# Low parts of the expert weights all on GpSimd, the hidden layer kept in PSUM, two chunks with plain float32 down products

## The chip, the cores and the metric

One Trainium2 chip, 8 cores, one program on all of them; there is no traffic between the cores. Core c takes batch entry c // 2 and half c % 2 of its sequence, 128 tokens. The metric is the device time in microseconds of the slowest core. The kernel before has a median of 74.31 us over 3 runs.

## The reference

`x` is (4, 256, 256). Two gated residual blocks follow each other:

```
x = x + tanh(g_xattn) * mamba(ctx_1024, z = layernorm(x))
x = x + tanh(g_ffn)   * moe(layernorm(x))
```

```
mamba: x_in = in_proj(ctx); u = silu(conv(x_in)); dt = softplus(...), B, C from u
       state = exp(dt * A) * state + dt * u * B      # scan over 256 tokens, 16 states per channel
       y = (sum over states of C * state + D * u) * silu(z)
moe:   w = softmax of the top 8 of 32 router logits, zero elsewhere
       h[t,e,i] = silu(x . w_gate[e,i]) * (x . w_up[e,i]) * w[t,e]    # 32 experts of 96 units
       out[t]   = sum over e, i of h[t,e,i] * w_down[e,:,i]
```

All is float32. The 32 x 96 = 3072 hidden units are dense work: every expert is computed for every token.

## The kernel before, in words

The program is written by hand: each of the five engines has its own queue of instructions in a fixed order, and semaphores join them. The code of GpSimd is under `@block.gpsimd` (line 306), ScalarE's under `@block.scalar`, VectorE's under `@block.vector`, TensorE's under `@block.tensor`.

**The scan** (about 18 to 39 us of the span). The 16 states are taken in pairs, a step s = 0 to 7. For a step, TensorE makes exponents (`both_exponents`, line 939) from `diagA`, a set of diagonal matrices that GpSimd builds (`diagonal`, line 328, two instructions a step); ScalarE takes their exp into `ET` (`hist_decay`, line 501) and makes the decays `dA` of the own half (`own_decay`, line 507); GpSimd multiplies `ET` by `duT` (`leave_both`, line 368); TensorE sums that to the state at the start of the half (`states`, line 954); VectorE makes the drives, scans and multiplies by C (`drive` 705, `scan` 717, `product` 726). Beside it z is normalised and gated: VectorE makes the shift `nm1` = -mean * rstd (line 742), ScalarE makes `zn` and the sigmoid in three instructions, and GpSimd the product `sz` (line 406).

**The experts** (from about 43 us). The hidden units are in 8 chunks of 384. For the gate and up products every float32 weight is split in two float16 parts: ScalarE writes the high part (`split_high`, line 518, a whole chunk at once), GpSimd the low part, weight minus high (`split_low(c, w)`, line 377, once for the gate, w = 0, and once for the up weights, w = 1). TensorE then needs 18 float16 products for `gate(c)` and 18 for `up(c)` (lines 1061 and 1068). ScalarE takes the silu of the gate from PSUM (`silu`, line 593), VectorE multiplies by the router weight (line 805) and by the up product (line 813, which writes `hh` in SBUF), then h is split as the weights are: `hidden_high(c)` on ScalarE (line 599) writes the high part to `hT`, VectorE the low part (line 825, from `hh` and `hT`). The down weights are split too: high on ScalarE (`split_high_down`, line 529), low on VectorE for chunks 1, 2 and 4 (line 798) and on GpSimd for chunks 3, 5, 6 and 7 (line 384). `down(c)` is 9 float16 products (line 1098); `down(0)` is 3 float32 products of the unsplit `hh` and `wd` (line 1085). TensorE's order is gate(0), up(0), gate(1), up(1), routing, and then gate(c+2), up(c+2), down(c) for c = 0 to 5, down(6), down(7). The split weights lie where the scan's buffers were: chunks 0 to 3 in `early`, 4 and 5 in `ET`, 6 and 7 in `X`; down parts in `diagA` (even chunks) and `dA` (odd ones).

The weights come by DMA from SyncE's queue in the order of use. The prediction's steps touch GpSimd's queue from line 386 on, ScalarE's from line 532 on, VectorE's lines 742 and 796 to 829, and TensorE's lines 979 to 1109.

Of the kernel before, what the change touches and what calls it, by code (L numbers as in the profile page):

```python
# [13 lines left out]
P = 128  # L14
# [29 lines left out]
ON_VECTOR = (1, 2, 4)  # L44
# [15 lines left out]
def build(nc, first, small, eye, later, dt_w, sel, xz, xr, w_gu, w_dn, out):  # L60
    with ExitStack() as stack:  # L61
# [30 lines left out]
        nm1 = sb("nm1", [P, H])  # L92
        zn = sb("zn", [P, H, T])
# [128 lines left out]
        def U(c):  # L222
# [85 lines left out]
        def _(pool):  # L308
# [93 lines left out]
            leave_both(6)
            leave_both(7)
# [3 lines left out]
            split_low(1, 0)  # L407
            split_low(1, 1)
            split_low(2, 0)
            split_low(2, 1)  # L410
            for c in range(3, 7):
# [9 lines left out]
        def _(act):  # L421
# [89 lines left out]
            def split_high(c):  # L511
# [659 lines left out]
```

## Time and profile before

| what | value |
|---|---|
| runs | 74.31, 74.46, 74.3 us; median 74.31 |
| profiled execution | 74.48 us; span of its slowest core 72.7 us, the cores 71.7 to 72.7 |
| busy in the span | PE 90%, GpSimd (POOL) 80%, VectorE (DVE) 77%, ScalarE (ACT) 72% |
| granted TensorE clock | 1.00 on core 0 |
| DMA | 10.65 MB, nearly all in the first half of the span |

The span runs from the first to the last instruction of a core; the execution's own time is 1.78 us longer than that of core 0, the slowest. Times in rows are microseconds from the span's start. A share of busy time is a mean over the two stages, which have different limits; what a wait costs is read from the stage it is in.

### The profile page before, as it was taken

The numbers are of one execution on the slowest core, as the hardware profiler recorded it, in microseconds if no ns is written. First come the engines' busy times: TensorE is split into PE (matmuls) and PEld (weight loads), VectorE is DVE, ScalarE is ACT, GpSimd is POOL, SyncE is SP. The second block draws the span as 40 slices with busy tenths as digits, with TensorE's granted clock in tenths as the row PEclk, the third lists the DMA queues.
The fourth block names the chain that finished last, engine by engine and source line by source line (L and its number), as shares of the span: only waits on it lengthen the run. The fifth ranks groups of instructions, "written<-read, shape, count | busy, mean of one in ns | idle before, by whom it ended". The sixth has DMA issues, their size and how long they took to land.

```text
span 72.7 us, 1678 instructions; the slowest of 8 cores (71.7 to 72.7 us)
## 1 busy us (share of the span) xinstructions
PE 65.2 (90%) x608; PEld 52.7 (73%) x610; DVE 55.8 (77%) x94; ACT 52.2 (72%) x109; POOL 58.5 (80%) x61
## 2 busy tenths in 40 slices
PE   5999889779999989999999969999999699999550
PEld 2348559457799969988993159998999599897430
DVE  4007953897999989999896565997879999998730
ACT  3348489879558999999999887919596966861100
POOL 2019933489999879996799999999999999999800
PEclk9999999999999999999999999999999999999999
DMA  0989999998999999999500000000000000000002
GB/s 8 205 173 247 298 338 291 341 297 330 307 352 335 335 392 318 341 338 299 199 17 0 0 0 0 0 9 0 0 0 0 0 9 0 0 9 0 0 0 72
DMA packets 2584, 10.65 MB, mean 146 GB/s; under 512 B 520, under 2 KB 1032, under 8 KB 2320
## 3 DMA queue, kind: packets, MB, share of 16 engines
q1 hardware_dynamic: 2432, 10.52, 46.0%
q8 instruction: 5, 0.08, 0.4%
q10 hardware_dynamic: 144, 0.02, 0.3%
q14 instruction: 3, 0.02, 0.2%
HBM read 10.41 MB, written 0.13 MB: 145 GB/s over the span
## 4 chain that ended last, share of the span: by engine, by line
POOL 44%; ACT 24%; PE 13%; DVE 8%; issue 4%; POOLq 3%; DVEq 0%; ACTq 0%
POOL early L377 13%; POOL X L377 12%; POOL ET L377 10%; ACT dA L507 8%; POOL dA L384 8%; PE ps L843 5%; ACT ET L501 4%; ACT early L518 3%; POOLq L61 3%; DVE ch L640 2%; DVE ch L644 2%; ACT L439 2%; PE ps L1098 2%; PE ps L857 2%; PE ps L954 1%
## 5 line engine op out<-in xcount | busy, mean ns | idle before, releaser
L377 POOL TENSOR_TENSOR early<-wgu,early 128x768 f16<-128x768 f32 x8 | 13.0, 1650 | 0.0
L328 POOL TENSOR_TENSOR diagA<-ident,Aneg 128x256 f32<-128x256 f32 x14 | 8.2, 612 | 4.1 <-DVE Aneg L632 4.1
L843 PE MATMUL ps<-zeros 128*128 128x512 bf16 x24 | 8.3, 465 | 1.0 <-POOL zeros L309 0.9
L507 ACT ACTIVATE dA<-dt,Aneg 128x127 f32<-128x127 f32 x28 | 8.9, 393 | 0.0
L717 DVE TENSOR_TENSOR_SCAN X<-dA,ps 128x512 f32<-128x512 f32 x7 | 8.5, 1215 | 0.3 <-ACT dA L507 0.2
L368 POOL TENSOR_TENSOR ET<-ET,duT 128x512 f32<-128x512 f32 x6 | 7.7, 1279 | 1.3 <-ACT ET L501 1.2
L377 POOL TENSOR_TENSOR X<-wgu,X 128x768 f16<-128x768 f32 x4 | 8.6, 2166 | 0.0
L954 PEld LDWEIGHTS ps<-Bh,ET 128*128 128x128 f32 x56 | 6.9, 191 | 1.1 <-issue 0.7
L954 PE MATMUL ps<-Bh,ET 128*128 128x1 f32 x56 | 7.1, 247 | 0.5 <-POOL ET L368 0.4
L825 DVE TENSOR_TENSOR hT<-softplus,hT 128x384 f16<-128x384 f32 x7 | 7.0, 997 | 0.4 <-ACT hT L599 0.4
L377 POOL TENSOR_TENSOR ET<-wgu,ET 128x768 f16<-128x768 f32 x4 | 7.2, 1824 | 0.0
L1061 PE MATMUL ps<-xhi,early 128*128 128x128 f16 x96 | 6.7, 219 | 0.3 <-ACT xhi L583 0.3
L593 ACT ACTIVATE softplus<-ps 128x384 f32<-128x384 f32 x8 | 3.8, 490 | 4.4 <-PE ps L1068 2.8
L939 PE MATMUL ps<-diagA,tail 128*128 128x256 f32 x24 | 6.5, 393 | 0.0
L1061 PEld LDWEIGHTS ps<-xhi,early 128*128 128x128 f16 x96 | 5.8, 98 | 0.7 <-issue 0.6
L843 PEld LDWEIGHTS ps<-zeros 128*128 128x128 bf16 x26 | 2.6, 114 | 4.6 <-issue 1.7
L518 ACT ACTIVATE early<-wgu 128x1536 f16<-128x1536 f32 x4 | 5.9, 1475 | 0.0
L384 POOL TENSOR_TENSOR dA<-wd,dA 128x768 f16<-128x768 f32 x3 | 5.9, 1960 | 0.0
L813 DVE TENSOR_TENSOR softplus<-ps,softplus 128x384 f32<-128x384 f32 x8 | 4.5, 558 | 1.3 <-PE ps L1085 0.7
L599 ACT ACTIVATE hT<-softplus 128x384 f16<-128x384 f32 x7 | 3.6, 517 | 2.5 <-PE ps L1098 1.6
L705 DVE TENSOR_TENSOR ps<-du,ps 128x512 f32<-128x512 f32 x7 | 4.8, 692 | 0.7
L1098 PE MATMUL ps<-dA,hT 128*128 128x256 f16 x36 | 4.6, 272 | 0.8 <-POOL dA L384 0.8
(156 smaller groups left out, 166.0 us busy)
## 6 DMA issues: line engine op xcount, KB each, us to landing
wgu<-w_gu SPq DMA_DIRECT2D x8, 768.0 KB, 18.5
wd<-w_dn SPq DMA_DIRECT2D x2, 1536.0 KB, 20.6
pk<-first SPq DMA_DIRECT2D x1, 257.5 KB, 3.6
xzs<-xz SPq DMA_DIRECT2D x1, 256.0 KB, 5.0
pk<-later SPq DMA_DIRECT2D x1, 193.0 KB, 5.0
xrs<-xr SPq DMA_DIRECT2D x1, 128.0 KB, 16.2
out<-softplus SPq DMA_DIRECT2D x1, 128.0 KB, 1.7
ident<-eye SPq DMA_DIRECT2D x1, 64.0 KB, 3.6
```

The source lines that it names most:

```text
L328: nc.gpsimd.tensor_tensor(diagA[:, h, i:i + PAIR, :], ident[:, :].unsqueeze(1).to_broadcast([P, PAIR, P]), Aneg[:, h * NS + PAIR * s:h * N ...
L368: nc.gpsimd.tensor_tensor(ET[:, s - 1, :, :, :], ET[:, s - 1, :, :, :], duT[:, :].rearrange("p (h d) -> p h d", h=H).unsqueeze(2).to_broad ...
L377: nc.gpsimd.tensor_tensor(lo.rearrange("p k c -> p (k c)"), wgu[:, c, w, :, :].rearrange("p k c -> p (k c)"), hi.rearrange("p k c -> p (k ...
L384: nc.gpsimd.tensor_tensor(wd_parts(c)[:, 1, :, :], wd[:, c * CM:(c + 1) * CM, :], wd_parts(c)[:, 0, :, :], ALU.subtract).then_inc(pool_low, 1)
L507: ins = nc.scalar.activation(dA[:, n - PAIR, h, 1:], dt[:, h, T + 1:], ACT.Exp, scale=Aneg[:, h * NS + n:h * NS + n + 1])
L518: nc.scalar.activation(slot(c)[:, 0, :, :, :].rearrange("p w k c -> p (w k c)"), wgu[:, c, :, :, :].rearrange("p w k c -> p (w k c)"), ACT ...
L717: nc.vector.tensor_tensor_scan(X[:, n, :, :].rearrange("p k h t -> p (k h t)"), dA[:, n, :, :].rearrange("p k h t -> p (k h t)"), drives(s ...
L825: nc.vector.tensor_tensor(hT[:, c % 2, 1, :], hh[:, c % 2, :], hT[:, c % 2, 0, :], ALU.subtract).then_inc(hT_low, 1)
L843: ins = mm(ps[:, bank, :], zeros[:, :].to_broadcast([P, P]), zeros[:, :].to_broadcast([P, 512]), start=True, stop=True, skip_group_check=True)
L939: return mm(args(s)[:, h * PAIR * P:(h + 1) * PAIR * P], tail[:, h, :], diagA[:, h, i:i + PAIR, :].rearrange("p k d -> p (k d)"), start=Tr ...
L954: ins = mm(drives(s)[:, j * T:j * T + 1], ET[:, s - 1, h, k, :], Bh[:, n:n + 1], start=False, stop=True, skip_group_check=True)
L1061: mm(bank[:, units], part[:, a, w, k, units], xhi[:, k, :], start=(k == 0 and a == 0 and i == 0), stop=False, skip_group_check=True)
```

## The change

- **h in PSUM.** For chunks 2 to 7 VectorE writes h back over the up product in its PSUM bank, and both halves of h are made from there; `up(c+3)`, which uses the bank next, waits for the low part of h(c). For chunks 0 and 1 h goes to SBUF.
- **Two chunks with float32 downs.** `down(1)` is like `down(0)`; chunk 1's down weights and h are no longer split (`WHOLE = 2`).
- **All low parts on GpSimd.** VectorE's three splits of down weights (chunks 1, 2, 4) are gone; GpSimd makes chunks 2 to 7.
- **Diagonals early.** The diagonals of steps 5 and 6 move from GpSimd's scan part to its prologue, ahead of and between `one_plus`.
- **Low parts in halves in the scan.** Chunks 0 and 1 are split in pieces of half the size, seven of the eight ahead of `sz`; ScalarE writes the high parts of chunks 0, 1 and 2 in halves.
- **z's shift on ScalarE.** VectorE makes `minus` = -mean early; ScalarE multiplies it by rstd, in two instructions of 128x1. The instruction of line 742 is gone from VectorE's scan.
- **Order.** On TensorE `both_exponents(3)` goes ahead of `states(1)`. On ScalarE steps 2 and 3's own decays go ahead of `hist_decay(2)`, and the expert stage's splits are in another order.

```diff
-ON_VECTOR = (1, 2, 4)
+WHOLE = 2
...
             pool.wait_ge(A_ready, 1)
-            for s in range(1, 5):
+            for s in range(1, 6):
                 diagonals(s)
+            diagonal(6, 0)
             one_plus(0)
             one_plus(1)
+            diagonal(6, 1)
...
+            def split_low_half(c, w, k):
+
+                pool.wait_ge(high_done, 2 * c + w + 1)
+                nc.gpsimd.tensor_tensor(slot(c)[:, 1, w, k, :], wgu[:, c, w, k, :], slot(c)[:, 0, w, k, :],
                                         ALU.subtract).then_inc((low_gate, low_up)[w], 1)
...
+            for h in range(H):
+                nc.scalar.activation(nm1[:, h:h + 1], minus[:, h:h + 1], ACT.Identity,
+                                     scale=rs1[:, h:h + 1]).then_inc(z_shift, 1)
...
             def hidden_high(c):
                 act.wait_ge(h_done, c + 1)
-                if c >= 3:
+                if c >= WHOLE + 2:
                     act.wait_ge(down_done, c - 1)
-                nc.scalar.activation(hT[:, c % 2, 0, :], hh[:, c % 2, :], ACT.Copy).then_inc(hT_kept, 1)
+                nc.scalar.activation(hT[:, c % 2, 0, :], U(c), ACT.Copy).then_inc(hT_kept, 1)
...
+            dve.wait_ge(z_mean, H)
+            nc.vector.tensor_scalar(minus[:, :], mv1[:, :, 0], -1.0, None, ALU.mult).then_inc(z_minus, 1)
...
             drive(2)
-            dve.wait_ge(z_rstd, 1)
-            nc.vector.scalar_tensor_tensor(nm1[:, :], mv1[:, :, 0], -1.0, rs1[:, :], ALU.mult, ALU.mult).then_inc(z_shift, 1)
...
-            def split_low_down(c):
-                dve.wait_ge(high_down, c)
-                nc.vector.tensor_tensor(wd_parts(c)[:, 1, :, :], wd[:, c * CM:(c + 1) * CM, :], wd_parts(c)[:, 0, :, :],
-                                        ALU.subtract).then_inc(vector_low, 1)
...
-                if c == 2:
-                    dve.wait_ge(down_done, 1)
-                elif c > 2:
-                    dve.wait_ge(hT_kept, c - 2)
-                nc.vector.tensor_tensor(hh[:, c % 2, :], U(c), sg[:, c % 2, :], ALU.mult).then_inc(h_done, 1)
+                nc.vector.tensor_tensor(hh[:, c, :] if c < WHOLE else U(c), U(c), sg[:, c % 2, :], ALU.mult).then_inc(h_done, 1)
...
-                nc.vector.tensor_tensor(hT[:, c % 2, 1, :], hh[:, c % 2, :], hT[:, c % 2, 0, :],
+                dve.wait_ge(hT_kept, c - WHOLE + 1)
+                nc.vector.tensor_tensor(hT[:, c % 2, 1, :], U(c), hT[:, c % 2, 0, :],
                                         ALU.subtract).then_inc(hT_low, 1)
...
             def up(c):
-                if c >= SUMS:
+                if c >= SUMS + WHOLE:
+                    pe.wait_ge(hT_low, c - SUMS - WHOLE + 1)
+                elif c >= SUMS:
                     pe.wait_ge(h_done, c - SUMS + 1)
...
             def down(c):
 
-                if c == 0:
-                    pe.wait_ge(h_done, 1)
+                if c < WHOLE:
+                    pe.wait_ge(h_done, c + 1)
                     pe.wait_ge(wd_in[0], 16)
                     for i in range(CM):
-                        ins = mm(O, hh[:, 0, i * P:(i + 1) * P], wd[:, i, :], start=False, stop=True,
+                        ins = mm(O, hh[:, c, i * P:(i + 1) * P], wd[:, c * CM + i, :], start=False, stop=True,
```

GpSimd's queue in the scan, before (`diagA` is a diagonal, `ET<-ET,duT` is `leave_both`, `early<-wgu,early` a low part; line 406 makes `sz`):

```order
L368 TENSOR_TENSOR ET<-ET,duT 128x512
L328 TENSOR_TENSOR diagA<-ident,Aneg 128x256 x2
L368 TENSOR_TENSOR ET<-ET,duT 128x512
L328 TENSOR_TENSOR diagA<-ident,Aneg 128x256 x2
L368 TENSOR_TENSOR ET<-ET,duT 128x512
L377 TENSOR_TENSOR early<-wgu,early 128x768
L368 TENSOR_TENSOR ET<-ET,duT 128x512
L377 TENSOR_TENSOR early<-wgu,early 128x768
L368 TENSOR_TENSOR ET<-ET,duT 128x512 x2
L406 TENSOR_TENSOR sz<-zn,ez 128x256
L377 TENSOR_TENSOR early<-wgu,early 128x768 x6
```

The same place in the changed kernel:

```order
L370 TENSOR_TENSOR ET<-ET,duT 128x512
L387 TENSOR_TENSOR early<-wgu,early 128x384
L370 TENSOR_TENSOR ET<-ET,duT 128x512
L387 TENSOR_TENSOR early<-wgu,early 128x384 x2
L370 TENSOR_TENSOR ET<-ET,duT 128x512
L387 TENSOR_TENSOR early<-wgu,early 128x384
L370 TENSOR_TENSOR ET<-ET,duT 128x512
L387 TENSOR_TENSOR early<-wgu,early 128x384 x2
L370 TENSOR_TENSOR ET<-ET,duT 128x512
L417 TENSOR_TENSOR sz<-zn,ez 128x256
L387 TENSOR_TENSOR early<-wgu,early 128x384
L379 TENSOR_TENSOR early<-wgu,early 128x768 x4
```

Four diagonals have left the scan, seven half pieces stand there in place of two whole ones, and one half piece is left behind `sz`.

TensorE's queue at the start of the scan, before (`ps<-bc,selT` is `b_rows(1)`, `ps<-Bh,ET` is `states(1)`, the rows of line 939 are `both_exponents`, lines 989 and 993 start the sum Y):

```order
L939 MATMUL ps<-diagA,tail 128x256 x2
L908 MATMUL ps<-bc,selT 128x128 x4
L954 MATMUL ps<-Bh,ET 128x1 x4
L989 MATMUL ps<-zeros 128x256
L993 MATMUL ps<-diagD,u 128x128 x2
L939 MATMUL ps<-diagA,tail 128x256 x2
L954 MATMUL ps<-Bh,ET 128x1 x4
```

and now:

```order
L951 MATMUL ps<-diagA,tail 128x256 x2
L920 MATMUL ps<-bc,selT 128x128 x4
L951 MATMUL ps<-diagA,tail 128x256 x2
L966 MATMUL ps<-Bh,ET 128x1 x4
L1002 MATMUL ps<-zeros 128x256
L1006 MATMUL ps<-diagD,u 128x128 x2
L966 MATMUL ps<-Bh,ET 128x1 x4
```

The exponents of step 3 have moved ahead of the states of step 1.

VectorE's queue in the expert stage, before (from `weighted(2)` on; `softplus` is the buffer that holds `sg` and `hh`):

```order
L805 TENSOR_TENSOR softplus<-softplus,ps 128x384
L813 TENSOR_TENSOR softplus<-ps,softplus 128x384
L825 TENSOR_TENSOR hT<-softplus,hT 128x384
L798 TENSOR_TENSOR diagA<-wd,diagA 128x768
L805 TENSOR_TENSOR softplus<-softplus,ps 128x384
L813 TENSOR_TENSOR softplus<-ps,softplus 128x384
L825 TENSOR_TENSOR hT<-softplus,hT 128x384
```

and, from `weighted(3)` on, now:

```order
L825 TENSOR_TENSOR softplus<-softplus,ps 128x384
L829 TENSOR_TENSOR ps<-ps,softplus 128x384
L840 TENSOR_TENSOR hT<-ps,hT 128x384
L825 TENSOR_TENSOR softplus<-softplus,ps 128x384
L829 TENSOR_TENSOR ps<-ps,softplus 128x384
L840 TENSOR_TENSOR hT<-ps,hT 128x384
```

The split of down weights is gone, and each of the three that are left has at most one input in SBUF.

## Rows read from the trace of the kernel before

**Rows 1.** The page's chain that ended last, share of the span by engine.

```profile
POOL 44%; ACT 24%; PE 13%; DVE 8%; issue 4%; POOLq 3%; DVEq 0%; ACTq 0%
```

**Rows 2.** The chain in order of time: start, us, what; its GpSimd part begins and VectorE ends it.

```profile
35.07 0.72 POOL sz L406
...
70.09 0.48 DVE softplus L833
```

**Rows 3.** Timeline of GpSimd, 45 to 69 us: start, us, engine, line, operation.

```profile
45.38 1.65 POOL L377 TENSOR_TENSOR ET<-wgu,ET 128x768 f16<-128x768 f32 x1
46.99 2.37 POOL L377 TENSOR_TENSOR ET<-wgu,ET 128x768 f16<-128x768 f32 x1
...
52.53 1.96 POOL L377 TENSOR_TENSOR X<-wgu,X 128x768 f16<-128x768 f32 x1
54.45 2.37 POOL L377 TENSOR_TENSOR X<-wgu,X 128x768 f16<-128x768 f32 x1
56.78 1.97 POOL L384 TENSOR_TENSOR dA<-wd,dA 128x768 f16<-128x768 f32 x1
...
66.81 1.95 POOL L384 TENSOR_TENSOR dA<-wd,dA 128x768 f16<-128x768 f32 x1
```

**Rows 4.** Timeline of VectorE in the expert stage, 45 to 57 us.

```profile
45.91 1.93 DVE L798 TENSOR_TENSOR dA<-wd,dA 128x768 f16<-128x768 f32 x1
...
53.37 1.95 DVE L798 TENSOR_TENSOR diagA<-wd,diagA 128x768 f16<-128x768 f32 x1 [0.38 <-ACT diagA L529]
...
56.34 0.90 DVE L825 TENSOR_TENSOR hT<-softplus,hT 128x384 f16<-128x384 f32 x1
```

**Rows 5.** Timeline of TensorE in the expert stage.

```profile
42.88 0.83 PE L1061 MATMUL ps<-xhi,early 128*128 128x128 f16 x12 [0.35 <-ACT xhi L583]
...
49.56 1.51 PE L1085 MATMUL ps<-wd,softplus 128*128 128x256 f32 x6
...
57.30 0.50 PE L1098 MATMUL ps<-diagA,hT 128*128 128x256 f16 x3 [0.57 <-DVE hT L825]
57.63 0.83 PE L1061 MATMUL ps<-xhi,ET 128*128 128x128 f16 x12
...
59.65 1.15 PE L1098 MATMUL ps<-dA,hT 128*128 128x256 f16 x9
60.63 0.83 PE L1061 MATMUL ps<-xhi,X 128*128 128x128 f16 x12
```

**Rows 6.** Timeline of VectorE in the scan.

```profile
20.59 0.96 DVE L742 SCALAR_TENSOR_TENSOR nm<-mv,rs 128x2 f32<-128x2 f32 x1
21.47 1.21 DVE L717 TENSOR_TENSOR_SCAN X<-dA,ps 128x512 f32<-128x512 f32 x1
...
26.88 1.22 DVE L717 TENSOR_TENSOR_SCAN X<-dA,ps 128x512 f32<-128x512 f32 x1 [0.23 <-ACT dA L507]
```

**Rows 7.** Timeline of TensorE at the start of the scan.

```profile
19.54 1.05 PE L954 MATMUL ps<-Bh,ET 128*128 128x1 f32 x8 [0.15 <-DVE ps L705]
...
21.01 1.03 PE L939 MATMUL ps<-diagA,tail 128*128 128x256 f32 x4
```

**Rows 8.** Timeline of ScalarE: a step of the scan, and the high part of chunk 2.

```profile
22.07 0.60 ACT L501 ACTIVATE ET<-ps 128x512 f32<-128x512 f32 x1 [1.12 <-PE ps L939]
...
36.06 1.47 ACT L518 ACTIVATE early<-wgu 128x1536 f16<-128x1536 f32 x1
```

**Rows 9.** Groups by line and shape: count, busy us, mean ns of one, idle before.

```profile
L328 POOL TENSOR_TENSOR diagA<-ident,Aneg 128x256 f32<-128x256 f32 x14 | 8.2, 612 | 4.1 <-DVE Aneg L632 4.1
...
L368 POOL TENSOR_TENSOR ET<-ET,duT 128x512 f32<-128x512 f32 x6 | 7.7, 1279 | 1.3 <-ACT ET L501 1.2
...
L529 ACT ACTIVATE dA<-wd 128x768 f16<-128x768 f32 x4 | 3.3, 830 | 0.0
...
L360 POOL TENSOR_TENSOR ET<-ET,duT 128x256 f32<-128x256 f32 x2 | 1.4, 726 | 0.1
...
L318 POOL TENSOR_SCALAR softplus<-softplus 128x256 f32<-128x256 f32 x2 | 0.8, 404 | 2.3 <-ACT softplus L442 2.3
```

More of the change, by code:

```diff
@@ L389, in _ @@
                                     c2("D").unsqueeze(2).to_broadcast([P, H, P]), ALU.mult).then_inc(diagD_ready, 1)
-            diagonal(5, 0)
+            diagonal(7, 0)
             pool.wait_ge(duT_kept, 1)
             leave_first()
-            diagonal(5, 1)
+            diagonal(7, 1)
             leave_both(2)
-            diagonals(6)
+            split_low_half(0, 0, 0)
             leave_both(3)
-            diagonals(7)
+            split_low_half(0, 0, 1)
             leave_both(4)
-            split_low(0, 0)
+            split_low_half(0, 1, 0)
+            split_low_half(0, 1, 1)
             leave_both(5)
-            split_low(0, 1)
+            split_low_half(1, 0, 0)
             leave_both(6)
+            split_low_half(1, 0, 1)
+            split_low_half(1, 1, 0)
             leave_both(7)
@@ L406, in _ @@
             nc.gpsimd.tensor_tensor(sz[:, :, :], zn[:, :, :], ez[:, :, :], ALU.mult).then_inc(sz_ready, 1)
[L407 to L411, printed above, removed]
+            split_low_half(1, 1, 1)
+            for c in range(2, 6):
                 split_low(c, 0)
                 split_low(c, 1)
+            split_low(6, 0)
+            split_low(6, 1)
+            split_low_down(2)
             split_low_down(3)
+            split_low_down(4)
             split_low(7, 0)
@@ L519, in split_high, with split_high_half @@
                                      wgu[:, c, :, :, :].rearrange("p w k c -> p (w k c)"),
+                                     ACT.Copy).then_inc(high_done, 2)
+            def split_high_half(c, w):
+                act.wait_ge(gu_in[c], 16)
+                nc.scalar.activation(slot(c)[:, 0, w, :, :].rearrange("p k c -> p (k c)"),
+                                     wgu[:, c, w, :, :].rearrange("p k c -> p (k c)"),
                                      ACT.Copy).then_inc(high_done, 1)
@@ L545, in _ @@
             own_decay(7)
+            split_high_half(1, 0)
             hist_decay(5)
@@ L568, in _ @@
             own_decay(15)
-            split_high(2)
+            split_high_half(2, 0)
+            split_high_half(2, 1)
             act.wait_ge(tg_ready, 1)
@@ L604, in _ @@
             nc.scalar.activation(x2[:, :], xp, ACT.Copy).then_inc(x2_kept, 1)
+            split_high(6)
             silu(2)
-            split_high(6)
-            hidden_high(1)
             silu(3)
-            split_high_down(2)
             hidden_high(2)
             split_high_down(3)
+            split_high_down(4)
             silu(4)
+            hidden_high(3)
             split_high(7)
-            hidden_high(3)
-            split_high_down(4)
             silu(5)
@@ L986, in _ @@
             b_rows(1)
+            both_exponents(3)
             states(1)
@@ L994, in _ @@
                    skip_group_check=True)
-            both_exponents(3)
             for s in range(1, STEPS):
@@ L1088, in down @@
                     return
-                pe.wait_ge(hT_kept, c)
-                if c in ON_VECTOR:
-                    pe.wait_ge(vector_low, ON_VECTOR.index(c) + 1)
-                else:
-                    pe.wait_ge(pool_low, c - sum(v < c for v in ON_VECTOR))
+                pe.wait_ge(hT_kept, c - WHOLE + 1)
+                pe.wait_ge(low_down, c - WHOLE + 1)
                 for a in range(2):
                     if a:
-                        pe.wait_ge(hT_low, c)
+                        pe.wait_ge(hT_low, c - WHOLE + 1)
                     for i, b in ((i, b) for i in range(CM) for b in range(2 - a)):
```

52 lines of the change are left out of this document (26 added, 26 removed).

## The prediction

> **What bounds the kernel now.** Read first the chain that ended last: GpSimd has 44% of it, ScalarE 24%, TensorE 13% [rows 1]. So TensorE, busiest at 90%, does not set the end. In order of time, the chain's GpSimd part begins with `sz`, which ends at 35.07 + 0.72 = 35.79, and VectorE's last instruction starts at 70.09 [rows 2]. Between them GpSimd's timeline is a row of splits without a gap, up to 66.81 + 1.95 = 68.76 [rows 3]. They are 18 pieces of 128x768: fourteen low parts of gate and up weights, four of down weights. They take 32.97 us.
>
> Next, look at how long one piece is. The first starts 1.61 us before the next, and the others should look like it, for all have 768 elements. Yet some take 2.37, 1.96 or 1.97 [rows 3]. Beside them stand VectorE's rows [rows 4]. VectorE's split at 45.91 lasts until 47.84; GpSimd's piece that starts at 46.99 is the one with 2.37. The split at 53.37 lasts until 55.32, and the piece from 54.45 has 2.37. The subtraction at 56.34 lasts until 57.24, and the piece from 56.78 has 1.97. In all three the VectorE instruction takes both inputs from SBUF (line 798 or 825). It seems to wait for the running piece, then to run while the next piece waits: 0.7 us lost for a split, 0.3 for a subtraction. Eighteen pieces of 1.61 would be 28.98, so such losses are worth 3.99 us.
>
> Where the product of line 813 overlaps a piece (one input in PSUM), nothing is lost. The Trainium skill, "SBUF — State Buffer", section "Who interferes with whom", says that a VectorE instruction with two SBUF inputs and a GpSimd one that reads SBUF exclude each other for a whole instruction, and one with at most one SBUF input does not contend outside its two-port modes; by that rule the 3.99 us goes entirely, by the rows alone something between nothing and all of it may stay.
>
> **The change, part by part.**
>
> *The expert stage on GpSimd.* VectorE's three splits go, and the six subtractions that are left read h from PSUM, so none has two SBUF inputs. I take 1.61 for each piece; the other end is what each place costs today: 1.61 in `early`, (52.53 - 45.38) / 4 = 1.79 in `ET`, (56.78 - 52.53) / 2 = 2.13 in `X`, and 1.93 for a down piece (1.97 less the overlap of 0.04) [rows 3]. I take the low end because the piece at 45.38 goes from `wgu` to `ET` in 1.65 and its neighbour of the same shape in 2.37: place does not explain that, VectorE's row does. Behind `sz` there are now a half piece and 18 whole ones (chunks 2 to 7 gate and up: 12, downs of chunks 2 to 7: 6). The first whole one waits for the high part of chunk 2, which ScalarE begins at 36.06 today [rows 8]; I take 35.8 (below) and a half of 0.83 [rows 9], so GpSimd starts at about 36.7. It ends at 36.7 + 18 x 1.61 = 65.7, three us earlier than now, with two pieces' worth of work taken over from VectorE.
>
> *The expert stage on TensorE.* With GpSimd that early, TensorE's own work becomes the limit. From rows 5: gate(0) starts at 42.88 and down(0) at 49.56, which is 6.68. The three float32 products take 1.51 to the end of the last. A gate and an up take 59.65 - 57.63 = 2.02. Nine float16 products take 60.63 - 59.65 = 0.98 to the next block, or 1.15 to the end of the last; with the same overlap the float32 ones take 1.34 to the next block. So without any wait: 6.68 + 1.34 + 2.02 (chunk 3) + 1.34 (down(1), float32 now: 0.36 more than nine float16 ones) + 4 x (2.02 + 0.98) (chunks 4 to 7 with downs 2 to 5) + 0.98 + 1.15 + 0.04 to VectorE's last instruction = 25.55. Today it is 70.09 - 42.88 = 27.21. The stage gets 1.66 shorter. GpSimd's last piece must be there when down(7) starts, 24.4 after gate(0), at about 66.9; it is, by 1.0 us after the 0.15 that TensorE takes to react. It would set the end again from (66.75 - 36.7) / 18 = 1.67 a piece.
>
> *What is late next there.* `up(c+3)` waits for VectorE's low part of h(c) in place of `h_done`. That low part is queued behind `weighted(c+1)`, which needs `up(c+1)`; a gate, an up and a down of TensorE (3.0 us) lie between that and `up(c+3)`. A product and a subtraction of VectorE, at no more than 0.9 each [rows 4], are done by then. `hidden_high(7)` waits for down(5); its copy (between half of a down split's 0.83 and the whole, [rows 9]) and a subtraction of up to 0.9 take 1.3 to 1.7, and down(6) with six products of down(7) gives 1.6. That is the tightest place, from 0.3 us to spare to 0.1 short. ScalarE has one split of down weights less, and VectorE three: at no cost.
>
> *The scan.* VectorE's instruction of line 742 goes: it held scan(1) from 20.59 to 21.47 [rows 6], for two elements, by a GpSimd piece again. But scan(1) also needs `states(1)`, and that now stands behind `both_exponents(3)`. States now run from 19.54 for 1.05, and such a pair of exponents takes 1.03, or 0.9 to the next block [rows 7]; moved ahead it puts the end of `states(1)` at 21.2 to 21.4. What the one gives back, the other takes: scan(1) starts at 21.2 to 21.5, against 21.47. What the move buys is on ScalarE: its wait of 1.12 for the exponents of step 3 [rows 8] goes. ScalarE is on the chain until `sz`, and VectorE waits for it by 0.23 at scan(3) [rows 6]. With over a us in hand ScalarE stays ahead, so the scan is VectorE's alone. I take 0.4 for this wait and one more like it late in the scan, where z's three instructions delay the decays: gate(0) at 42.5. Bounds: nothing, and 0.4 with the whole of 21.47 - 20.59 = 0.88.
>
> ScalarE also gets two shifts of one column. Each costs something between nothing and the 0.60 of an exp of 512 columns [rows 8]; I take 0.2. A high part in halves costs 2 x 0.83 - 1.47 = 0.2 more, for three chunks: 1.0 in all, against idle time of 1.12 and more. The end of its scan part moves from 36.06 to about 35.8. The z chain, and `sz`, come no later.
>
> GpSimd in the scan: four diagonals leave (4 x 0.61); they now stand where it waits 2.3 us for `one_plus` [rows 9], and cost nothing there. Seven halves replace two whole pieces. A half costs between 1.65 / 2 = 0.83 and, by `leave_both` with 1279 for 512 elements and 726 for 256 [rows 9], a fixed 0.17 more, 0.9. That is 6.3 against 3.3: three us come, 2.4 go, and I take it as even. A `leave_both` can be held by one or two halves where a whole piece held it before. If the diagonals' new place did cost, it would be up to 4 x 0.61 - 2.3 = 0.1.
>
> *Sum.* 0.4 + 1.66 = 2.06 off the profiled execution of 74.48 gives 72.42. That execution lies 0.17 above the median of 74.31; against the median the forecast is **72.3 us**.
>
> **The rivals.**
>
> 1. *The collisions stay for the six subtractions or the down pieces.* The pieces of line 384 all show 1.95 to 1.97 [rows 3], never 1.65, so it is not shown that they can do better. Then GpSimd ends 6 x 0.32 = 1.9 later, at 67.6, and sets the end: 67.6 + 0.15 + 1.15 + 0.04 = 69.0 against 70.09, so 74.31 - 1.1 = 73.2. Against it: one subtraction stands beside each of these pieces. The Trainium skill, "GPSIMD Engine Reference", section "Engine selection", advises against two-input elementwise work on GpSimd, about twice as slow as VectorE; by that, the two pieces taken over would be better left on VectorE, and in this rival alone that would tell.
>
> 2. *TensorE's chain of h gets waits.* Today there is one of 0.57 for the low part of h [rows 5]. If five of the six split downs wait 0.3 each through the new order (copy from PSUM, then subtraction, with ScalarE's splits between them), 1.5 us are lost: 73.8.
>
> 3. *Slower: the length of a piece is a matter of its place.* If 1.79, 2.13 and 1.93 belong to `ET`, `X` and the down buffers, the work moved to GpSimd makes the end worse: 4 x 1.61 + 4 x 1.79 + 4 x 2.13 + 6 x 1.93 = 33.7, from 36.7 to 70.4, and with 1.34 behind it the last instruction starts at 71.7, 1.6 later than now: 75.9. It decides from (68.76 - 36.7) / 18 = 1.78 a piece. Against it: 1.65 and 2.37 in the same place.
>
> 4. *The scan gives nothing or loses.* ScalarE's added 1.0 us falls where VectorE waits for decays late in the scan; 0.4 lost in place of 0.4 won: 73.1. And the other way, if scan(1) starts as early as 20.6: 71.5.
>
> **How the numbers follow.** The forecast gets 0.62; rival 1 0.14; rival 2 0.10; rival 3 0.04; rival 4 0.07; 0.03 for something that I don't see. The range from 71.6 to 73.4 takes in the forecast, rival 1, most of rival 4 and the lower bound of the scan (0.7 less); rivals 2 and 3 and the unseen stay out. Faster by over 0.2% (about what a measurement of this kernel can tell from no change) is all but rival 3 and a part of the unseen: 0.94; within it 0.02; slower 0.04.
>
> **What would show it.** Right: every piece of 768 on GpSimd at 1.65, down pieces too; GpSimd ends by 66 us; TensorE's rows from gate(0) on have no idle time of note and take 25.6 us to VectorE's last instruction; TensorE, not GpSimd, has the largest share of the chain's last 25 us; scan(1) starts near 21.4 and VectorE waits for no decay. Wrong: down pieces at 1.95; waits before line 1110 on `hT`; a start of gate(0) later than 42.9; a last wait of TensorE for a low part.

## The result, and the profile after

The changed kernel has a median of 71.98 us (71.9 to 72.08, four executions); the kernel before, on the same chip, 74.35 us. The ratio is 0.968, with a 95% interval from 0.966 to 0.970. The forecast was 72.3 us. One execution each of the kernel before (75.93 us), of `whole_3` (81.89) and of `decays_behind` (80.91), with cores of one die at a granted clock of 0.82 to 0.93, is left out of every comparison below. The profiled execution took 72.08 us; its cores have spans of 69.5 to 70.3 us at a granted clock of 0.997 to 1.00.

The page of the profile after: busy time, and the chain that ended last by engine.

```profile
PE 64.3 (92%) x605; PEld 53.3 (76%) x607; DVE 46.2 (66%) x90; ACT 51.5 (73%) x112; POOL 58.3 (83%) x67
PE 55%; ACT 29%; DVE 8%; issue 4%; POOL 0%; ACTq 0%; DVEq 0%; POOLq 0%
```

GpSimd has gone from 44% of the chain [rows 1] to nothing, although its busy share has risen. TensorE has 55%. Its timeline in the expert stage (core 0, as in all fences unless another core is named):

```profile
41.92 0.83 PE L1076 MATMUL ps<-xhi,early 128*128 128x128 f16 x12 [0.35 <-ACT xhi L609]
...
48.59 1.51 PE L1100 MATMUL ps<-wd,softplus 128*128 128x256 f32 x6
...
51.95 1.51 PE L1100 MATMUL ps<-wd,softplus 128*128 128x256 f32 x6
53.30 0.83 PE L1076 MATMUL ps<-xhi,ET 128*128 128x128 f16 x12
...
66.26 1.15 PE L1110 MATMUL ps<-dA,hT 128*128 128x256 f16 x9
```

After the wait of 0.35 ahead of gate(0), no row of this view up to 66.26 notes idle time. Before there was one of 0.57 for the low part of h [rows 5], and the last down waited 0.77 for GpSimd's last piece; that wait set the end:

```profile
68.91 1.14 PE L1098 MATMUL ps<-dA,hT 128*128 128x256 f16 x9 [0.77 <-POOL dA L384]
```

In the changed kernel the two float32 downs start 3.36 apart, which is the 2.02 + 1.34 of the prediction.

GpSimd behind `sz`:

```profile
34.34 0.73 POOL L417 TENSOR_TENSOR sz<-zn,ez 128x256 f32<-128x256 f32 x1 [0.58 <-ACT ez L591]
35.03 0.92 POOL L387 TENSOR_TENSOR early<-wgu,early 128x384 f16<-128x384 f32 x1
36.31 6.45 POOL L379 TENSOR_TENSOR early<-wgu,early 128x768 f16<-128x768 f32 x4 [0.36 <-ACT early L536]
42.73 6.46 POOL L379 TENSOR_TENSOR ET<-wgu,ET 128x768 f16<-128x768 f32 x4
49.15 3.25 POOL L379 TENSOR_TENSOR X<-wgu,X 128x768 f16<-128x768 f32 x2
52.35 1.65 POOL L392 TENSOR_TENSOR diagA<-wd,diagA 128x768 f16<-128x768 f32 x1
...
62.17 1.65 POOL L392 TENSOR_TENSOR diagA<-wd,diagA 128x768 f16<-128x768 f32 x1 [0.15 <-ACT diagA L547]
63.78 1.65 POOL L392 TENSOR_TENSOR dA<-wd,dA 128x768 f16<-128x768 f32 x1
```

Every piece takes 1.65, or 1.61 to the next start, in `ET`, `X` and `dA` too, where some pieces took 1.96 to 2.37 [rows 3]. Eighteen pieces end at 65.43, and down(7), which needs the last of them, starts at 66.26.

VectorE, from the first scan of the own half to the end:

```profile
20.95 1.22 DVE L744 TENSOR_TENSOR_SCAN X<-dA,ps 128x512 f32<-128x512 f32 x1 [0.55 <-PE ps L966]
...
26.05 1.21 DVE L744 TENSOR_TENSOR_SCAN X<-dA,ps 128x512 f32<-128x512 f32 x1
...
33.70 1.21 DVE L744 TENSOR_TENSOR_SCAN X<-dA,ps 128x512 f32<-128x512 f32 x1
...
52.80 0.55 DVE L840 TENSOR_TENSOR hT<-ps,hT 128x384 f16<-128x384 f32 x1
...
66.13 0.56 DVE L840 TENSOR_TENSOR hT<-ps,hT 128x384 f16<-128x384 f32 x1 [0.43 <-ACT hT L625]
67.44 0.48 DVE L845 SCALAR_TENSOR_TENSOR softplus<-ps,tg,x 128x256 f32<-128x256 f32 x1 [0.76 <-PE ps L1110]
```

The subtraction takes 0.55 where it took 0.90 [rows 4]. scan(1) now waits for its states; scan(3), which waited 0.23 for a decay [rows 6], waits for nothing.

Starts on VectorE and TensorE divide the time. The first mark is VectorE's second full scan, at 17.67 before and 17.39 after on core 0. It lies between 16.7 and 17.7 from core to core in both profiles, so those 0.28 us are not the change's. All cores give the rows below, which are core 0's, within 0.05.

| from, to | before | after | difference | forecast |
|---|---|---|---|---|
| second full scan to scan(1) | 3.80 | 3.56 | -0.24 | 0 |
| scan(1) to scan(7) | 15.18 | 14.68 | -0.50 | -0.4 |
| scan(7) to gate(0) | 6.23 | 6.29 | +0.06 | 0 |
| gate(0) to VectorE's last | 27.21 | 25.52 | -1.69 | -1.66 |
| sum | 52.42 | 50.05 | -2.37 | -2.06 |

In the experiments "the scan" means the first two rows (18.98 before, 18.24 after), and "the tail" is the time from VectorE's `bn_stats` of x to its last instruction: 29.91 before, 28.28 after. Ratios are to the kernel before, in executions on the same chip.

### The profile page after: what moved, and what is told of

It reads as the page before. It is cut to its first block, busy times and chain, and to the rows that moved or that the text cites. A ratio compares the mean times of both kernels' runs of the same rounds, so it can differ in the third digit from the quotient of the medians.

```text
span 70.2 us, 1694 instructions; the slowest of 8 cores (69.5 to 70.3 us)
## 1 busy us (share of the span) xinstructions
PE 64.3 (92%) x605; PEld 53.3 (76%) x607; DVE 46.2 (66%) x90; ACT 51.5 (73%) x112; POOL 58.3 (83%) x67
## 4 chain that ended last, share of the span: by engine, by line
PE 55%; ACT 29%; DVE 8%; issue 4%; POOL 0%; ACTq 0%; DVEq 0%; POOLq 0%
PE ps L1076 15%; ACT dA L519 8%; PE ps L1110 8%; PE ps L1083 8%; PE ps L855 6%; PE ps L951 4%; PE ps L1100 4%; ACT early L536 3%; PE ps L966 3%; ACT ET L513 2%; DVE ch L664 2%; DVE ch L668 2%; ACT ET L530 2%; ACT early L530 2%; ACT L451 2%
## 5 line engine op out<-in xcount | busy, mean ns | idle before, releaser
L825 DVE TENSOR_TENSOR softplus<-softplus,ps 128x384 f32<-128x384 f32 x8 | 4.4, 552 | 8.8 <-ACT softplus L619 7.1
L387 POOL TENSOR_TENSOR early<-wgu,early 128x384 f16<-128x384 f32 x8 | 7.2, 916 | 0.0
L379 POOL TENSOR_TENSOR early<-wgu,early 128x768 f16<-128x768 f32 x4 | 6.5, 1646 | 0.4 <-ACT early L536 0.4
L379 POOL TENSOR_TENSOR X<-wgu,X 128x768 f16<-128x768 f32 x4 | 6.5, 1650 | 0.0
L379 POOL TENSOR_TENSOR ET<-wgu,ET 128x768 f16<-128x768 f32 x4 | 6.5, 1658 | 0.0
L392 POOL TENSOR_TENSOR diagA<-wd,diagA 128x768 f16<-128x768 f32 x3 | 5.0, 1652 | 0.1
L976 PE MATMUL ps<-ident,X 128*128 128x128 f32 x32 | 5.0, 277 | 0.0
L753 DVE TENSOR_TENSOR X<-X,ps 128x512 f32<-128x512 f32 (+1 forms) x8 | 4.9, 617 | 0.2
L392 POOL TENSOR_TENSOR dA<-wd,dA 128x768 f16<-128x768 f32 x3 | 5.0, 1651 | 0.0
```

What stands on the lines that cost most here:

```text
L379: nc.gpsimd.tensor_tensor(lo.rearrange("p k c -> p (k c)"), wgu[:, c, w, :, :].rearrange("p k c -> p (k c)"), hi.rearrange("p k c -> p (k ...
L387: nc.gpsimd.tensor_tensor(slot(c)[:, 1, w, k, :], wgu[:, c, w, k, :], slot(c)[:, 0, w, k, :], ALU.subtract).then_inc((low_gate, low_up)[w], 1)
```

## The experiments

The theory: the low parts of h read PSUM, so nothing stops GpSimd's pieces, and TensorE's own work sets the tail; in the scan, the order of the exponents and the room on GpSimd take VectorE's waits away. The rivals: the tail got shorter because work moved between engines; and one part of the scan's edits does it all.

**h in SBUF again** (`h_in_sbuf`), in a buffer of three places, so that nothing else waits longer.

```diff
-                nc.scalar.activation(hT[:, c % 2, 0, :], U(c), ACT.Copy).then_inc(hT_kept, 1)
+                nc.scalar.activation(hT[:, c % 2, 0, :], hh[:, c % 3, :], ACT.Copy).then_inc(hT_kept, 1)
...
-                nc.vector.tensor_tensor(hh[:, c, :] if c < WHOLE else U(c), U(c), sg[:, c % 2, :], ALU.mult).then_inc(h_done, 1)
+                if c in (3, 4):
+                    dve.wait_ge(down_done, c - 2)
+                nc.vector.tensor_tensor(hh[:, c % 3, :], U(c), sg[:, c % 2, :], ALU.mult).then_inc(h_done, 1)
...
-                nc.vector.tensor_tensor(hT[:, c % 2, 1, :], U(c), hT[:, c % 2, 0, :],
+                nc.vector.tensor_tensor(hT[:, c % 2, 1, :], hh[:, c % 3, :], hT[:, c % 2, 0, :],
```

> The changed kernel with one thing undone: h of chunks 2 to 7 goes to SBUF again (three slots, so that no new wait arises), and ScalarE's copy and VectorE's subtraction read it there; up(c+3) still waits for the low part. Theory (two engines exclude each other): the subtraction has two SBUF inputs again, each of the five that run while GpSimd is busy makes one GpSimd piece some 0.33 us longer (1.96 in place of 1.65). GpSimd ends 5 x 0.33 = 1.65 later than its 65.4, at 67.1, past the 66.1 at which TensorE can wait for it no longer: 0.9 us slower than the changed kernel, 72.9, ratio to the kernel before 0.980; pieces in the trace at 1.96. Rival (h in PSUM changes only waits, the pieces got shorter because VectorE's splits left): pieces stay at 1.65, 72.0, ratio 0.968.

Measured: two of six executions took 73.2 us, ratio 0.984 [0.981, 0.988]: 1.2 slower than the changed kernel, where the theory had 0.9. The tail is 29.34. In the other four, 78.7 to 79.6 us, one or two cores lagged by about six. The profile is of one of these four. First its core 0, which is like all undisturbed ones, GpSimd and then VectorE:

```profile
53.95 1.97 POOL L392 TENSOR_TENSOR dA<-wd,dA 128x768 f16<-128x768 f32 x1
55.88 1.65 POOL L392 TENSOR_TENSOR diagA<-wd,diagA 128x768 f16<-128x768 f32 x1
57.48 3.89 POOL L379 TENSOR_TENSOR X<-wgu,X 128x768 f16<-128x768 f32 x2
```

```profile
52.79 1.62 DVE L842 TENSOR_TENSOR hT<-softplus,hT 128x384 f16<-128x384 f32 x1
...
56.15 1.78 DVE L842 TENSOR_TENSOR hT<-softplus,hT 128x384 f16<-128x384 f32 x1
...
65.14 2.24 DVE L842 TENSOR_TENSOR hT<-softplus,hT 128x384 f16<-128x384 f32 x2
```

The subtraction lasts from 52.79, through the rest of the running piece, until 54.41, and the piece issued at 53.95 gets 0.32 longer. The theory had five such losses; there are four, 1.28 in all, and less the wait of 0.15 that they use up they put GpSimd's last piece 1.09 later (64.87 instead of 63.78). The tail is 1.06 longer, but TensorE's last wait is not for that piece, as the theory had it. It is one of 0.88 for the low part of h(6), ahead of the last three products of down(6) at 66.98: that subtraction, the first of the two in the row at 65.14, starts as in the changed kernel and ends at 66.93, after GpSimd's last piece (66.51). So a collision costs both engines, and here the end was set through VectorE's side of it. Then core 3 of the same execution, VectorE, GpSimd and TensorE:

```profile
52.50 8.00 DVE L842 TENSOR_TENSOR hT<-softplus,hT 128x384 f16<-128x384 f32 x1
```

```profile
52.04 1.66 POOL L392 TENSOR_TENSOR diagA<-wd,diagA 128x768 f16<-128x768 f32 x1
53.64 1.66 POOL L392 TENSOR_TENSOR dA<-wd,dA 128x768 f16<-128x768 f32 x1
55.25 1.66 POOL L392 TENSOR_TENSOR diagA<-wd,diagA 128x768 f16<-128x768 f32 x1
56.84 3.25 POOL L379 TENSOR_TENSOR X<-wgu,X 128x768 f16<-128x768 f32 x2
65.05 1.64 POOL L392 TENSOR_TENSOR dA<-wd,dA 128x768 f16<-128x768 f32 x1 [4.96 <-ACT dA L547]
```

```profile
60.56 0.82 PE L1112 MATMUL ps<-diagA,hT 128*128 128x256 f16 x3 [4.72 <-DVE hT L842]
61.17 1.49 PE L1078 MATMUL ps<-xhi,ET 128*128 128x128 f16 x12
```

Here VectorE's instruction did not get in between the pieces: the running one and the four behind it took no longer than alone, and it ended 0.4 after the last of them, 8.00 us long. TensorE waited 4.72 for it, and its next twelve products took 1.49 rather than 0.83: with no product since 55.84, the granted clock fell from 1.00 between 58 and 59 us, was 0.50, the lower of its two levels (1.2 and 2.4 GHz), from 59 to 65, and 1.00 again from 66 on. A gate, an up and a down took 5.09 (61.17 to 66.26) instead of 2.99. That the other three executions of 78.7 to 79.6 us hold the same stall is not shown. The kernel before, with its subtractions in SBUF too, had no such execution beside these (74.2 to 74.8 us in eleven).

**h in PSUM alone, in the kernel before** (`before_h_in_psum`).

```diff
-                nc.vector.tensor_tensor(hh[:, c % 2, :], U(c), sg[:, c % 2, :], ALU.mult).then_inc(h_done, 1)
+                nc.vector.tensor_tensor(hh[:, 0, :] if c == 0 else U(c), U(c), sg[:, c % 2, :], ALU.mult).then_inc(h_done, 1)
...
-                nc.vector.tensor_tensor(hT[:, c % 2, 1, :], hh[:, c % 2, :], hT[:, c % 2, 0, :],
+                nc.vector.tensor_tensor(hT[:, c % 2, 1, :], U(c), hT[:, c % 2, 0, :],
...
-                if c >= SUMS:
+                if c >= SUMS + 1:
+                    pe.wait_ge(hT_low, c - SUMS)
+                elif c >= SUMS:
```

> The kernel before with one thing done: h of chunks 1 to 7 stays in PSUM, up(c+3) waits for its low part; VectorE keeps its three splits of down weights. Theory: the seven subtractions no longer collide, three splits do (0.72 each, 2.16 of the 3.99 us); GpSimd ends 1.8 earlier, at 66.9, and TensorE's own work (25.2 us from gate(0), which has one float32 down only) ends at about the same time: 1.7 to 1.8 us faster than before, 72.6, ratio 0.976. Rival 1 (the splits cause the loss, the subtractions little): 0.5 faster at most, 73.8. Rival 2 (the later release of the up bank makes TensorE wait): slower than 73.

Measured: 72.48 us, ratio 0.975 [0.972, 0.978]. The scan is unchanged (3.80 and 15.18), the tail is 27.99, shorter than in the changed kernel. VectorE's splits still collide (GpSimd, core 4):

```profile
45.13 7.19 POOL L377 TENSOR_TENSOR ET<-wgu,ET 128x768 f16<-128x768 f32 x4
52.28 3.98 POOL L377 TENSOR_TENSOR X<-wgu,X 128x768 f16<-128x768 f32 x2
56.22 1.64 POOL L384 TENSOR_TENSOR dA<-wd,dA 128x768 f16<-128x768 f32 x1
```

The four pieces in `ET` take 7.19 where the changed kernel has 6.46, one loss of 0.73; the down piece next to a subtraction takes 1.64. This one edit is worth 1.9 of the 2.4 us. It keeps the old order of ScalarE's expert stage, and gate(0) to VectorE's last takes 25.29, against 25.15 with the new order in `mix` below, which has the same single float32 down: the new order, which no run undoes by itself, and what else differs there are worth at most 0.14 in this stage.

**Two low parts on VectorE again** (`two_downs_on_vector`): down chunks 2 and 4, in the changed kernel.

```diff
+ON_VECTOR = (2, 4)
...
-            split_low_down(2)
...
-            split_low_down(4)
```

> The changed kernel with the low parts of chunks 2 and 4's down weights back on VectorE. Theory: GpSimd gets 3.2 us less work and 2 x 0.72 of collisions, so it ends 1.8 earlier than 65.4; TensorE, which is the bound, sees nothing: 72.0, ratio 0.968, no change from the changed kernel. Rival (moving the work to GpSimd is itself a gain, because VectorE's splits delay the chain of h): 0.5 slower or more, 72.5. Pieces of 2.37 beside the two splits are expected by both.

Measured: 72.11 us, ratio 0.969 [0.967, 0.972], tail 28.27: no difference. GpSimd did not end 1.8 earlier, as expected, but at 65.51: it waits 2.18 for a high part of ScalarE. Moving these parts to GpSimd bought nothing once h was in PSUM.

**A third float32 down** (`whole_3`).

```diff
-WHOLE = 2
+WHOLE = 3
...
-            split_low_down(2)
             split_low_down(3)
```

> The changed kernel with a third chunk of float32 down products (chunk 2): GpSimd has one piece less (1.61), TensorE 0.36 more. Theory (TensorE is the bound from gate(0) to the end): 0.36 slower, 72.35, ratio 0.973. Rival (GpSimd is still the bound, or a tie): same or up to 1 us faster, 71.0 to 72.0.

Measured: 72.39 us, ratio 0.973 [0.971, 0.976], tail 28.64. A chunk of float32 downs costs 0.36, the difference of 1.51 and 1.15 in TensorE's rows, in full, although GpSimd has a piece less. That shows that TensorE sets the tail.

**z's shift on VectorE again** (`shift_on_vector`).

```diff
-            for h in range(H):
-                nc.scalar.activation(nm1[:, h:h + 1], minus[:, h:h + 1], ACT.Identity,
-                                     scale=rs1[:, h:h + 1]).then_inc(z_shift, 1)
...
+            nc.vector.scalar_tensor_tensor(nm1[:, :], mv1[:, :, 0], -1.0, rs1[:, :], ALU.mult, ALU.mult).then_inc(z_shift, 1)
```

> The changed kernel with z's shift back on VectorE, as one instruction of 128x2 with two SBUF inputs between drive(2) and scan(1); ScalarE's two instructions and the early minus are gone. Theory (VectorE bounds the scan, and this instruction waits for the GpSimd piece beside it): it is issued at 20.39 while leave_both(2) runs until 21.25, so scan(1) starts at 21.3 instead of 20.94; 0.35 slower than the changed kernel, 72.3, ratio 0.973. Rival (VectorE waits for states(1) until 20.94 anyway, so the instruction hides there, and ScalarE is 0.4 freer): same or 0.1 to 0.3 faster, 71.7 to 72.0.

Measured: 72.27 us, ratio 0.971 [0.970, 0.973]. scan(1) comes 0.26 later (3.81), `sz` 0.37 earlier, and scan(7) to gate(0) takes 6.24; the rest is unchanged.

**The exponents of step 3 behind the states again** (`exponents_behind`).

```diff
-            both_exponents(3)
             states(1)
...
+            both_exponents(3)
```

> The changed kernel with both_exponents(3) back behind the start of Y. Theory: scan(1) starts 0.5 earlier, at 20.4, but ScalarE gets the exponents of step 3 at 21.4 instead of 20.0 and runs late by 0.3 to 1.0 until the end of the scan, where its decays have 0.2 in hand; the scan ends 0.1 to 0.6 later: 72.4, ratio 0.973. Rival (the scan is VectorE's alone): 0.5 faster, 71.5, ratio 0.961.

Measured: 73.41 us (73.32 to 73.45), ratio 0.987 [0.985, 0.988]: a miss by 1.0. In the profiled execution six of eight cores behave as expected and need 0.43 more than in the changed kernel: scan(1) starts 3.05 behind the second full scan, 0.50 earlier, but scan(1) to scan(7) takes 15.46, since VectorE waits 0.50 for a decay at scan(2) and ScalarE 1.25 for the exponents, and the tail is 28.43. The other two set the time. Windows of core 4, then of core 0, with PEclk the granted clock:

```profile
32.00:36.00 4.00, 3.84 (x32) 3.49 (x32) 3.65 (x6) 3.97 (x12) 3.45 (x4) 0.90 0.85 296
36.00:42.00 6.00, 5.91 (x32) 3.59 (x30) 3.01 (x8) 4.71 (x8) 5.66 (x4) 0.79 0.00 1
```

```profile
32.00:36.00 4.00, 3.84 (x36) 3.47 (x35) 3.66 (x5) 3.97 (x13) 3.49 (x5) 1.00 0.88 332
36.00:42.00 6.00, 5.44 (x34) 2.96 (x33) 4.00 (x9) 5.66 (x8) 5.64 (x5) 1.00 0.03 12
```

On core 4 the clock falls while TensorE is as busy as on core 0 (3.84 of 4.00; in the changed kernel's core 0 it is 3.96), and in finer windows it is 1.00 up to 35.0 us, 0.66 from 35.0 to 35.5, and 0.50, the lower of the two levels, from 35.5 to 38.5; up to 35.0 TensorE was busy nearly throughout, and between 35.0 and 35.5 for 0.36. Counted from the second full scan, `bn_stats` is 1.6 later than on core 0. One to three cores had it in each of the four executions, not always the same. Why on those is open.

**Own decays of steps 2 and 3 behind `hist_decay(2)` again** (`decays_behind`).

```diff
+            hist_decay(2)
             own_decay(2)
             own_decay(3)
-            hist_decay(2)
```

> The changed kernel with the own decays of steps 2 and 3 back behind hist_decay(2) on ScalarE. Theory: ScalarE's wait of 0.7 before hist_decay(2) comes back, but it waits 0.7 for exponents later (at 23.6) in the changed kernel, which swallows it: no change, 72.0, ratio 0.968. Rival (that order is what made the scan shorter): 0.3 to 0.7 slower, 72.3 to 72.7.

Measured: 72.1 us, ratio 0.969 [0.967, 0.970]. No difference.

**The diagonals back in the scan** (`diagonals_late`), and then **the diagonals early, alone, in the kernel before** (`before_diagonals`), which is the same edit the other way round.

```diff
-            for s in range(1, 6):
+            for s in range(1, 5):
...
             leave_both(2)
+            diagonals(6)
...
             leave_both(3)
+            diagonals(7)
```

> The changed kernel with the diagonals of steps 5 and 6 back in GpSimd's scan part (steps 5: around leave_first, 6 and 7: after leave_both(2) and (3)); the halves stay. Theory: GpSimd gets 2.4 us more in a stretch in which it has 0.6 us free before sz, so its multiplications of ET and sz come up to 1.8 later, and the states of the late steps hold the scan: 0.7 to 1.7 slower, 73.2, ratio 0.984; GpSimd's pieces behind sz end as much later. Rival (the diagonals' place does not matter): 72.0.

> The kernel before with one part of the change alone: the diagonals of step 5 and of step 6 in GpSimd's prologue, those of step 7 around leave_first, none behind it. TensorE's order, VectorE's instruction of line 742 and the expert stage stay. Theory A (the diagonals' place is worth its 2.4 us of GpSimd only where GpSimd is late for VectorE): before, VectorE waits at two scans for 0.23 and about 0.2 in all and GpSimd's last states wait 0.35; sz waits for ScalarE (0.43) all the same, so sz comes at most 0.3 earlier: 74.0 to 74.3 us, ratio 0.995 to 0.999, though with the other order of the change the same place is worth 1.77. The low parts behind sz start no earlier. Theory B (the diagonals are the main thing in the scan, whatever the order): scan(1) to scan(7) falls from 15.18 to 14.7 and sz comes 0.5 or more earlier: 73.8 us or less, ratio below 0.993.

Measured: `diagonals_late` takes 73.75 us, ratio 0.991 [0.990, 0.993]: 1.77 slower than the changed kernel, more than expected. scan(1) to scan(7) takes 16.15. VectorE there:

```profile
29.02 1.22 DVE L744 TENSOR_TENSOR_SCAN X<-dA,ps 128x512 f32<-128x512 f32 x1 [0.34 <-PE ps L966]
...
32.00 1.22 DVE L744 TENSOR_TENSOR_SCAN X<-dA,ps 128x512 f32<-128x512 f32 x1 [0.31 <-PE ps L966]
...
35.16 1.22 DVE L744 TENSOR_TENSOR_SCAN X<-dA,ps 128x512 f32<-128x512 f32 x1 [0.52 <-ACT dA L519]
```

VectorE waits for states, which wait 0.81 for GpSimd at 27.89, and once for a decay. But `before_diagonals` takes 74.4 us, ratio 1.000 [0.999, 1.001]; its scan and tail are those of before. GpSimd in it:

```profile
22.00 1.28 POOL L370 TENSOR_TENSOR ET<-ET,duT 128x512 f32<-128x512 f32 x1 [1.28 <-ACT ET L501]
25.01 1.27 POOL L370 TENSOR_TENSOR ET<-ET,duT 128x512 f32<-128x512 f32 x1 [1.73 <-ACT ET L501]
```

The room that the diagonals leave turns into waits of 1.28 and 1.73 for ScalarE. The place is worth nothing by itself, and 1.8 where low parts fill the room. Late diagonals with fewer low parts ahead of `sz` were not tried, so it stays open whether the change needs both.

**Whole pieces in the scan** (`whole_pieces`), ScalarE's halves kept.

```diff
             leave_both(2)
-            split_low_half(0, 0, 0)
             leave_both(3)
-            split_low_half(0, 0, 1)
+            split_low(0, 0)
             leave_both(4)
-            split_low_half(0, 1, 0)
-            split_low_half(0, 1, 1)
+            split_low(0, 1)
             leave_both(5)
-            split_low_half(1, 0, 0)
+            split_low(1, 0)
...
-            split_low_half(1, 1, 1)
+            split_low(1, 1)
```

> The changed kernel with GpSimd's low parts of chunks 0 and 1 in whole pieces again: (0, gate) behind leave_both(3), (0, up) behind leave_both(4), (1, gate) behind leave_both(5), (1, up) behind sz; ScalarE's high parts stay in halves. Theory A (the halves buy nothing): a whole piece of 1.65 takes the place of two halves of 0.92, so GpSimd's work gets 0.2 shorter a pair; leave_both(4), (5) and (6) end at about 26.2, 29.0 and 31.9 instead of 25.7, 28.7 and 30.7, and the states that need them start at 26.35, 29.18 and 31.88: just in time. Scan unchanged (14.68 from scan(1) to scan(7)), three whole pieces ahead of sz instead of three and a half, so GpSimd ends 0.7 later, at about 66.1, where TensorE needs the last piece for down(7) at about 66: 71.9 to 72.2 us, ratio 0.967 to 0.971. Theory B (the halves are what keeps the scan fed): leave_both(6) comes too late for states(6), VectorE waits 0.3 or more at scan(6) and the wait shows at bn_stats: 72.4 us or more, ratio 0.973.

Measured: 72.1 us, ratio 0.970 [0.968, 0.971]; scan 3.55 and 14.67, tail 28.28, `sz` as early. GpSimd's last piece ends at 65.57 on the cores that start like core 0 above, 0.14 later than in the changed kernel, where 0.7 was expected. On GpSimd, halves bought nothing.

**The best parts together** (`mix`): the changed kernel with one float32 chunk and the low down parts of chunks 1, 2 and 4 on VectorE. **And z's shift on GpSimd** (`mix_shift`), one instruction in its prologue.

```diff
-WHOLE = 2
+WHOLE = 1
+ON_VECTOR = (1, 2, 4)
...
```

> The changed kernel with one chunk of float32 downs instead of two, and the low parts of chunks 1, 2 and 4's down weights on VectorE as in the kernel before (h stays in PSUM). Theory (TensorE is the bound behind gate(0), GpSimd has room once h is in PSUM): TensorE has 0.36 less to do; GpSimd has two pieces less and three collisions of 0.72 more, 1.1 less in sum: 0.36 faster than the changed kernel, 71.6, ratio 0.963. Rival (VectorE's 1.9 us splits delay the chain of h, first before weighted(0)): 72.0 or more.

> As mix, and z's shift is made by one GpSimd instruction of 128x2 where GpSimd waits for dt (0.36 us wait at 13.5), so ScalarE's two go and VectorE gets none. Theory: ScalarE gains 0.37 in the scan; VectorE bounds the scan, so nothing or up to 0.2 of it shows: 71.5, ratio 0.961. Rival (ScalarE bounds the late scan): 0.3 faster than mix, 71.3. The other way: if the GpSimd instruction costs over 0.3, du comes late and the scan with it, 71.8.

Measured: `mix` takes 71.7 us, ratio 0.963 [0.962, 0.965], tail 27.92, which is 28.28 less 0.36; `mix_shift` 71.67 us with the same ratio. Both are faster than both kernels, by some 0.3 us against the changed one. `mix` on VectorE and on GpSimd:

```profile
44.97 1.83 DVE L834 TENSOR_TENSOR dA<-wd,dA 128x768 f16<-128x768 f32 x1
...
56.28 0.95 DVE L834 TENSOR_TENSOR diagA<-wd,diagA 128x768 f16<-128x768 f32 x1
```

```profile
42.73 7.19 POOL L380 TENSOR_TENSOR ET<-wgu,ET 128x768 f16<-128x768 f32 x4
...
56.55 3.80 POOL L380 TENSOR_TENSOR X<-wgu,X 128x768 f16<-128x768 f32 x2 [1.10 <-ACT X L529]
...
63.52 1.64 POOL L393 TENSOR_TENSOR dA<-wd,dA 128x768 f16<-128x768 f32 x1
```

The collisions are back, 0.73 for a split, and cost nothing: GpSimd's last piece ends at 65.16 and TensorE has no wait behind gate(0). The split that starts while GpSimd idles takes 0.95, less than GpSimd's 1.65; the two pieces that start beside it take 3.80 instead of 3.25.

## Why the prediction was right, and where it was off

**The expert stage.** 25.52 against 25.55 worked out. Pieces are 1.65 everywhere, down pieces too; `h_in_sbuf` brings the 1.97 back by the data's place alone, beside VectorE's six subtractions in the same order, and `whole_3` and `mix` move the tail by 0.36 either way, so TensorE sets it. The rule of the Trainium skill ("SBUF — State Buffer", section "Who interferes with whom") agrees with both: 1.97 with two SBUF inputs, 1.65 with one. The 8.00 us on core 3 of `h_in_sbuf` go beyond the one whole instruction that the prediction took from it: the subtraction was kept out for five.

**Who gets the credit.** The prediction took GpSimd's new load and the shorter stage together. The load is not needed: h in PSUM gives 1.9 alone (tail 27.99), TensorE's own time with one float32 chunk is a tail of 27.92 (`mix`), and the second chunk adds 0.36 to that. The other rule cited (the Trainium skill, "GPSIMD Engine Reference", section "Engine selection") had weight in rival 1 only; in fact the parts are free on either engine here (72.11 and 71.98), and the trace roughly agrees on the rate (0.95 and 1.65).

**The scan** is the term that was mis-sized: -0.4 forecast, -0.74 measured. Most of what was missed is scan(1), which I took as even because `states(1)` would come at 21.2 to 21.4. scan(1) came 3.56 behind the second full scan, which is 21.23 on the old scale, the early end of that; the sum should have had 0.24 for it. The waits gave 0.5 instead of 0.4: 0.31 at scan(3) and 0.18 at scan(6) are gone. I had put the late one down to z's three instructions; undoing z's shift brings none back (14.67), undoing the order of the exponents brings two (0.58, now at scan(2), and 0.19 at scan(6)). Each of the two edits gives about 0.5 without the other: against the scan's 18.98 before, `shift_on_vector` has 3.81 + 14.67 = 18.48 and the undisturbed cores of `exponents_behind` have 3.05 + 15.46 = 18.51. Both together give 0.74, so the gains overlap and cannot be added. With +0.06 ahead of gate(0), where ScalarE's `lv` now stands behind a high part until 39.92, and -0.03 in the stage, that is the 0.31 between 2.06 forecast and 2.37 measured. The early side was priced too small: the 0.88 given as its bound makes 71.4 of the sum of 72.25, not 71.5, and the range ended at 71.6. The result stayed inside.

**GpSimd in the scan** came out even, as taken, with seven half pieces ahead of `sz` (the list of the changed queue shows six, for it begins behind the first): `sz` starts 16.95 behind the second full scan instead of 17.40. A half takes 0.92 alone (0.9 taken). How thin the margin is was not foreseen: with 2.4 us more on it the scan loses 1.5.

**ScalarE.** Two shifts take 0.47 together (0.4 taken); two halves of a high part 1.56 against 1.47.

**The tightest place.** The row of line 840 at 66.13 ends at 66.69; down(7) starts at 66.26 and needs it after six of its nine products (0.98 x 6 / 9 = 0.65, at 66.91): about 0.2 to spare, within the 0.3 to -0.1 given.

**The rivals.** 1 (down pieces stay at 1.95) and 2 (TensorE waits on h) show in no row. 3 (length by place) is excluded by 1.65 in `ET`, `X`, `diagA` and `dA`. 4 had the scan between a loss and 20.6 for scan(1); it went about a third of the way to the early side.

## What to carry to other kernels

When an instruction on GpSimd is sometimes 0.3 to 0.7 us longer than its neighbours of the same shape, look at what VectorE runs beside it; one operand moved to PSUM was worth more than all the moved work. Work out which engine sets the end next before giving another one more: a low part on GpSimd and a float32 chunk on TensorE were bought with room that one had and the other had not. Test a move also without its companions: early diagonals are worth nothing alone and 1.8 us with the low parts that use their room.

## What the runs showed of the hardware

- A VectorE subtraction with two SBUF inputs can be kept out by GpSimd instructions that follow each other closely: 8.00 us through five pieces, where it took 0.54 to 1.80 on the other cores. In four of six executions of `h_in_sbuf` one or two cores lagged by about six us; one of these was profiled, and it shows this. In none of the kernel before that ran with it did a core lag so. What sets it off was not found.
- The granted clock of single cores fell to the lower level, 0.50, from 35.5 to 38.5 us in `exponents_behind` (cores 4 and 7), which is 0.79 and 0.76 between 36 and 42 and 0.976 over the span; in the changed kernel, which differs by the place of one block of four products, no core is below 0.995 over its span in four executions. The windows of 20 to 32 us show TensorE busy throughout on a core whose clock fell and on one whose clock did not.
